# Adaptive-layer-norm block: modulation as column-tiled row matmuls with a picking matmul, first rows of x loaded first, later layer norms' statistics in the loop

## The edit

Order of loads: the first rows of `x` come ahead of the two modulation weights `wm0` and `wm1`, and the rotation tables ahead of the second rows of `x`.

Modulation: a part was 16 products with `wm` as the 128 x 128 stationary operand and 4 moving columns (first two parts), or 4 products that accumulate into 4 rows, each with 512 moving columns (other four parts). Now every part has 4 stationary columns and 512 moving ones; in the first two parts the four slices k of the contraction write to output partitions 32k to 32k+3 without accumulating, are copied by ACT, and a matmul against the 0/1 matrix `pick` sums and turns them. In the other four parts each part has its own 32 partitions and accumulates over k there; one copy and four full transposes follow instead of four copies and sixteen small transposes. VectorE clears `p_t` and makes `pick` at the start.

Layer norms: statistics of sequence 1 stay ahead of the first rotation, its inverse root and normalisation go between the rotations. Statistics, inverse root and normalisation of sequences 2 and 3 go from the prologue and from group HKV-1 into group HKV-2, which is now written out after the loop (its last two tiles in group HKV-1). On GpSimd the scaling of the rotation tables moves from behind the six weight splits to behind the second.

```diff
--- before.py
+++ after.py
@@ -159,7 +159,8 @@
         wm = [over(f"wm{j}", room, [P, KT, D])
               for j, room in enumerate(["q0_hi", "q0_lo", "q1_hi", "q1_lo", "wo_s_hi", "wo_s_lo"])]
 
-        mod_rows = [over(f"mod_rows{i}", room, [B, 2, D]) for i, room in enumerate(["pT_hi", "pT_lo"])]
+        mod_rows, mod2_rows_kept = over("mod_rows", "pT_hi", [P, 2, D]), over("mod2_rows_kept", "pT_lo", [P, D])
+        pick = sb("pick", [P, B])
 
 
 
@@ -202,6 +203,8 @@
         x_loaded = [sem(f"x_loaded{i}") for i in range(B)]
         wqkv_loaded, wo_loaded = sem("wqkv_loaded"), sem("wo_loaded")
         c_turned, c_exped, cT_ready = sem("c_turned"), sem("c_exped"), sem("cT_ready")
+        rows_cleared, pick_ready = sem("rows_cleared"), sem("pick_ready")
+        mod_rows_ready, mod_kept = sem("mod_rows_ready"), sem("mod_kept")
         mod_ready, mod_copied = sem("mod_ready"), sem("mod_copied")
         dve_chain = sem("dve_chain")
         x_normed, acc_zeroed = sem("x_normed"), sem("acc_zeroed")
@@ -285,8 +288,9 @@
 
 
         def groups(eng, emit):
-            with eng.Fori(0, HKV - 1) as G:
+            with eng.Fori(0, HKV - 2) as G:
                 emit(G, 0)
+            emit(HKV - 2, 0, norm=True)
             emit(HKV - 1, 0, ln=True)
             with eng.Fori(HKV, NG - 1) as G:
                 emit(G, 1)
@@ -313,9 +317,9 @@
             def _(sp):
                 sp.dma_start(c_row[:, :], c).then_inc(c_loaded, 16)
                 sp.dma_start(tab[:, 2 * S + 4 * P:], tables[:, 2 * S + 4 * P:]).then_inc(ident_loaded, 16)
+                sp.dma_start(acc[:, 0:QB, :], x_rows[:, 0:QB, :]).then_inc(x_loaded[0], 16)
                 for j in range(2):
                     sp.dma_start(wm[j][:, :, :], wmod_k[:, :, j, :]).then_inc(wm_loaded[j], 16)
-                sp.dma_start(acc[:, 0:QB, :], x_rows[:, 0:QB, :]).then_inc(x_loaded[0], 16)
 
                 def load_qkv(g):
                     sp.dma_start(wq_in[:, :, :], wq_g[:, :, g, :]).then_inc(wqkv_loaded, 16)
@@ -326,8 +330,8 @@
                     sp.dma_start(wo_in[:, :, :], wo_g[:, g, :, :]).then_inc(wo_loaded, 16)
 
                 load_qkv(0)
+                sp.dma_start(tab[:, 0:2 * S + 4 * P], tables[:, 0:2 * S + 4 * P]).then_inc(tab_loaded, 16)
                 sp.dma_start(acc[:, QB:2 * QB, :], x_rows[:, QB:2 * QB, :]).then_inc(x_loaded[1], 16)
-                sp.dma_start(tab[:, 0:2 * S + 4 * P], tables[:, 0:2 * S + 4 * P]).then_inc(tab_loaded, 16)
                 load_wo(0)
                 for j in range(2, 6):
                     sp.dma_start(wm[j][:, :, :], wmod_k[:, :, j, :]).then_inc(wm2_loaded, 16)
@@ -337,7 +341,7 @@
                 def reload_x(b):
                     sp.dma_start(xr[:, b * QB:(b + 1) * QB, :], x_rows[:, b * QB:(b + 1) * QB, :]).then_inc(x_loaded[b], 16)
 
-                def group(G, half, ln=False, last=False):
+                def group(G, half, norm=False, ln=False, last=False):
                     if last:
 
                         sp.wait_ge(w_split, G * PIECES + QKV_PIECES)
@@ -381,15 +385,20 @@
                     mm = pe.transpose(p_w[:, k * B:(k + 1) * B], c_row[:, k * P:(k + 1) * P], ident[0:B, 0:B])
                 mm.then_inc(c_turned, 1)
 
-                pe.wait_ge(cT_ready, 1)
-                for j in range(2):
+                def mod_partials(j):
+
                     pe.wait_ge(wm_loaded[j], 16)
+                    for k in range(KT):
+                        mm = pe.matmul(p_t[32 * k:32 * k + B, j, :], cT[:, k, :], wm[j][:, k, :], start=True, stop=True)
+                    mm.then_inc(mod_rows_ready, 1)
+
+                def mod_columns(j):
+
+                    pe.wait_ge(mod_kept, j + 1)
                     for n in range(KT):
-                        for k in range(KT):
-                            at = (j * KT + n) * B
-                            mm = pe.matmul(p_o[:, at:at + B], wm[j][:, k, n * P:(n + 1) * P], cT[:, k, :],
-                                           start=(k == 0), stop=(k == KT - 1))
-                mm.then_inc(mod_ready, 1)
+                        at = (j * KT + n) * B
+                        mm = pe.matmul(p_o[:, at:at + B], mod_rows[:, j, n * P:(n + 1) * P], pick[:, :], start=True, stop=True)
+                    mm.then_inc(mod_ready, 1)
 
                 def turn_rows(n, b, k, dst):
 
@@ -442,8 +451,17 @@
                         mm = pe.transpose(p_t[:, 0, h * P:(h + 1) * P], probs[:, h, :], ident)
                     mm.then_inc(turned, 1)
 
-                for n in range(KT):
-                    turn_rows(n, 0, n, ring[n % 2])
+                pe.wait_ge(cT_ready, 1)
+                pe.wait_ge(rows_cleared, 1)
+                mod_partials(0)
+                turn_rows(0, 0, 0, ring[0])
+                turn_rows(1, 0, 1, ring[1])
+                mod_partials(1)
+                pe.wait_ge(pick_ready, 1)
+                mod_columns(0)
+                mod_columns(1)
+                turn_rows(2, 0, 2, ring[0])
+                turn_rows(3, 0, 3, ring[1])
                 pe.wait_ge(h_done, KT)
                 for m in range(len(PROJ) * MM):
                     n = KT + m // MM
@@ -454,21 +472,19 @@
                 scores(0, 0, 0, 0)
 
                 pe.wait_ge(wm2_loaded, 64)
-                for i, (j, dst) in enumerate(zip(MOD2, (p_o, p_w, p_t[:, 0, :], p_t[:, 1, :]))):
-                    for k in range(KT):
-                        mm = pe.matmul(dst[0:B, :], cT[:, k, :], wm[j][:, k, :], start=(k == 0), stop=(k == KT - 1))
-                    mm.then_inc(mod2_rows, 1)
-                for i in range(len(MOD2)):
-                    pe.wait_ge(mod2_kept, i + 1)
-                    for k in range(KT):
-                        at = (i * KT + k) * B
-                        mm = pe.transpose(p_o[:, at:at + B], mod_rows[i // 2][:, i % 2, k * P:(k + 1) * P], ident[0:B, 0:B])
+                for k in range(KT):
+                    for i, j in enumerate(MOD2):
+                        mm = pe.matmul(p_t[32 * i:32 * i + B, 1, :], cT[:, k, :], wm[j][:, k, :], start=(k == 0), stop=(k == KT - 1))
+                mm.then_inc(mod2_rows, 1)
+                pe.wait_ge(mod2_kept, 1)
+                for k in range(KT):
+                    mm = pe.transpose(p_o[:, k * P:(k + 1) * P], mod2_rows_kept[:, k * P:(k + 1) * P], ident)
                 mm.then_inc(mod2_ready, 1)
+                turn_probs(0, start=True)
                 pe.wait_ge(mod2_copied, 3)
-                turn_probs(0, start=True)
                 pe.wait_ge(h_done, PAIR * KT)
 
-                def group(G, half, ln=False, last=False):
+                def group(G, half, norm=False, ln=False, last=False):
                     for b in range(PAIR):
                         past = past_ln(G, half, b, ln)
                         idle = last and b == 1
@@ -673,6 +689,9 @@
                         weight_hi(qkv_hi[i])
 
                 wo_hi, qkv_hi = split_pieces(0)
+                for j in range(2):
+                    act.wait_ge(mod_rows_ready, j + 1)
+                    nc.scalar.copy(mod_rows[:, j, :], p_t[:, j, :]).then_inc(mod_kept, 1)
                 act.wait_ge(wqkv_loaded, 48)
                 for piece in qkv_hi:
                     weight_hi(piece)
@@ -687,12 +706,11 @@
                 for k in range(KT):
                     rows_hi(rows_at(1) + k, KT + k, 1, k)
                 exps(0)
-                for i, src in enumerate((p_o, p_w, p_t[:, 0, :], p_t[:, 1, :])):
-                    act.wait_ge(mod2_rows, i + 1)
-                    nc.scalar.copy(mod_rows[i // 2][:, i % 2, :], src[0:B, :]).then_inc(mod2_kept, 1)
+                act.wait_ge(mod2_rows, 1)
+                nc.scalar.copy(mod2_rows_kept[:, :], p_t[:, 1, :]).then_inc(mod2_kept, 1)
                 probs_hi(0)
 
-                def group(G, half, ln=False, last=False):
+                def group(G, half, norm=False, ln=False, last=False):
                     for b in range(PAIR):
                         past = past_ln(G, half, b, ln)
                         idle = last and b == 1
@@ -806,6 +824,10 @@
             @block.vector
             def _(dve):
 
+                nc.vector.memset(p_t[:, :, :], 0.0).then_inc(rows_cleared, 1)
+                dve.wait_ge(ident_loaded, 16)
+                nc.vector.tensor_reduce(pick[:, :], ident.rearrange("p (k q) -> p q k", k=KT)[:, 0:B, :], AX.X,
+                                        ALU.add).then_inc(pick_ready, 1)
                 dve.wait_ge(c_exped, 1)
                 chain = [0]
 
@@ -820,11 +842,17 @@
                 nc.vector.tensor_tensor(cT[:, :, :], p_w[:, 0:KT * B].rearrange("p (k b) -> p k b", b=B),
                                         c_exp[:, :].rearrange("p (k b) -> p k b", b=B), ALU.mult).then_inc(cT_ready, 1)
 
-                def row_stats(lo, hi):
+                def stats_of(lo, hi):
                     for t in range(lo, hi):
                         if t % QB == 0:
```

(47 more changed lines are left out.)

## The program it belongs to

```python
mod = (_silu(L0_c) @ L0_wmod).reshape(L0_c.shape[0], 6, 1, -1)
sa, ca, ga, sb, cb, gb = (mod[:, 0], mod[:, 1], mod[:, 2], mod[:, 3], mod[:, 4], mod[:, 5])
ga = (2 * (ga >= 0) - 1) * jnp.maximum(jnp.abs(ga), 0.25)
gb = (2 * (gb >= 0) - 1) * jnp.maximum(jnp.abs(gb), 0.25)
h = _layernorm(x, axis=-1) * (1 + ca) + sa
x = x + ga * _L0_attn_ref(h, L0_attn_wq, L0_attn_wk, L0_attn_wv, L0_attn_wo)
h = _layernorm(x, axis=-1) * (1 + cb) + sb
x = x + gb * _L0_ffn_ref(h, L0_ffn_W_base, L0_ffn_b_base, L0_ffn_W_router, L0_ffn_A, L0_ffn_B)
```

## Where the time went without the edit

| | |
|---|---|
| time, median of 3 | 1556.99 us (1552.45 to 1557.22) |
| the profiled execution: its own time, its span | 1552.57 us, 1550.9 us |
| busy share PE, PEld, DVE, ACT, POOL | 94%, 77%, 70%, 51%, 53% |
| mean granted TensorE clock | 0.986 |
| chain that ended last, by engine | PE 65%, DVE 13%, issue 8%, POOL 6%, ACT 6% |
| DMA | 64.09 MB, 41 GB/s over the span |

### Its profile

The page is one execution under the profiler, slowest core; times in us unless marked ns, Lnnn a source line. Parts: engine busy times, 40 slices in busy tenths (PEclk is TensorE's granted clock), DMA queues, the critical chain, the costliest instruction groups (busy, mean ns, idle before and its releaser), DMA issues.

```text
span 1550.9 us, 23552 instructions
## 1 busy us (share of the span) xinstructions
PE 1452.3 (94%) x7376; PEld 1195.0 (77%) x7376; DVE 1085.6 (70%) x1786; ACT 794.6 (51%) x2109; POOL 817.1 (53%) x701
## 2 busy tenths in 40 slices
PE   5899999999999999998999999999999999987687
PEld 5488888888888888877788888888888888865565
DVE  6767666766676766777676677667766766677784
ACT  1355555555555555555555555555555555543231
POOL 2555455545455556456555555564554555456354
PEclk9999999999999999999999999999999999997799
DMA  9101010100101010101001010101010101110011
GB/s 355 50 28 42 27 41 27 41 27 18 50 0 41 27 41 27 41 28 41 28 8 61 0 41 27 41 27 41 27 41 27 41 27 41 55 61 1 1 54 54
DMA packets 48811, 64.09 MB, mean 41 GB/s; under 512 B 5756, under 2 KB 22268, under 8 KB 48776
## 3 DMA queue, kind: packets, MB, share of 16 engines
q1 hardware_dynamic: 48776, 63.67, 12.6%
HBM read 59.47 MB, written 4.19 MB: 41 GB/s over the span
## 4 chain that ended last, share of the span: by engine, by line
PE 65%; DVE 13%; issue 8%; POOL 6%; ACT 6%; DMA 1%; DVEq 0%; POOLq 0%; SPq 0%; ACTq 0%
PE ring L417 21%; PE p_w L530 17%; PE p_s L431 11%; PE p_o L510 5%; POOL kT_lo L1198 3%; PE p_o L518 3%; DVE p_s L877 3%; PE p_t L442 3%; POOL swap L1194 3%; ACT p_s L658 3%; DVE nmax L879 2%; DVE v_lo L1008 1%; ACT swap L645 1%; ACT swap L644 1%; PE ring L481 1%
## 5 line engine op out<-in xcount | busy, mean ns | idle before, releaser
L417 PE MATMUL ring<-hT,wq_s_hi 128*128 128x512 f32 x1024 | 324.6, 394 | 4.2 <-DVE hT L939 3.2
L1194 POOL TENSOR_TENSOR swap<-swap,tab 128x512 f32<-128x512 f32 x129 | 168.1, 1303 | 270.0 <-ACT swap L645 270.0
L658 ACT ACTIVATE p_s<-p_s,nmax 128x128 f32<-128x128 f32 x512 | 174.4, 341 | 175.4 <-DVE nmax L879 175.4
L868 DVE TENSOR_TENSOR rot<-rot,swap 128x512 f32<-128x512 f32 x160 | 182.5, 1141 | 74.1 <-POOL swap L1194 68.8
L417 PEld LDWEIGHTS ring<-hT,wq_s_hi 128*128 128x128 f32 x1024 | 189.5, 190 | 42.3 <-DVE hT L939 3.6
L530 PE MATMUL p_w<-wo_s_hi,oT_hi 128*128 128x512 f32 x512 | 214.3, 419 | 1.1 <-DVE oT_lo L929 1.1
L530 PE MATMUL p_w<-wo_s_hi,oT_lo 128*128 128x512 f32 x512 | 202.9, 396 | 0.0
L530 PE MATMUL p_w<-wo_s_lo,oT_hi 128*128 128x512 f32 x512 | 201.6, 394 | 0.0
L417 PE MATMUL ring<-hT,wq_s_lo 128*128 128x512 f32 x512 | 200.5, 392 | 0.0
L649 ACT CAST q_hi<-rot 128x512 fp32r<-128x512 f32 x128 | 79.6, 622 | 191.8 <-DVE rot L868 191.0
L1212 POOL TENSOR_TENSOR wo_s_lo<-wo_in,wo_s_hi 128x512 fp32r<-128x512 f32 x64 | 81.4, 1292 | 172.9 <-ACT wo_s_hi L652 172.9
(11 more groups left out here) (215 smaller groups left out, 3354.5 us busy)
## 6 DMA issues: line engine op xcount, KB each, us to landing
wq_in<-in_L_attn_wq SPq DMA_DIRECT2D x16, 1024.0 KB, 5.6
wo_in<-in_L_attn_wo SPq DMA_DIRECT2D x16, 1024.0 KB, 5.3
wm<-in_L_wmod SPq DMA_DIRECT2D x6, 1024.0 KB, 13.6
acc<-in_L_attn_x SPq DMA_DIRECT2D x4, 1024.0 KB, 12.8
wk_in<-in_L_attn_wk SPq DMA_DIRECT2D x16, 256.0 KB, 5.9
wv_in<-in_L_attn_wv SPq DMA_DIRECT2D x16, 256.0 KB, 6.4
xr<-in_L_attn_x SPq DMA_DIRECT2D x4, 1024.0 KB, 6.6
out<-rot SPq DMA_DIRECT2D x8, 256.0 KB, 2.0
```

Of the source, the lines that this page charges most:

```text
L417: mm = pe.matmul(dst[:, :], lhs, hT[b_next][rhs][:, k, :], start=(at == 0), stop=(at == MM - 1))
L658: nc.scalar.activation(p_s[:, h, 0:P], p_s[:, h, 0:P], ACT.Exp, bias=nmax[:, h:h + 1], accum_out=rsum[:, h:h + 1]).then_inc(exped, 1)
L868: nc.vector.tensor_tensor(rot[par][:, :], rot[par][:, :], swap[par][:, :], ALU.add).then_inc(rope_sum, 1)
L1194: nc.gpsimd.tensor_tensor(swap[par][:, :], swap[par][:, :], sin, ALU.mult).then_inc(sin_done, 1)
```

## A guess before measuring

TensorE was taken to bound the loop (busy 98.11 of 100 us), with two latency stretches setting its start. Savings of 5 + 9 + 1 = 15 us (7 without overlap) gave 1542 us, range 1534 to 1552.

## On the chip

The edit hardly moved the run time (-0.37%).

The changed kernel takes 1549.05 us (median of 7, 1547.98 to 1556.49) against 1555.75 us (median of 7, 1552.45 to 1558.14): ratio 0.9963, 95% interval 0.9948 to 0.9979. It is 6.7 us faster where 15 us were forecast. The profiled execution took 1549.86 us.

The account below looks back on a forecast made before the run.

Parts of the forecast that it names:

- the first stretch: Prologue start, VectorE waiting for the first rows of x until 12.74 us; about 5 us gained there should reach the end.
- Loading x first saves 5.5 us: Start of the prologue: x, loaded ahead of two modulation weights, should land near 7 us instead of 12.74, saving 5.5 us.
- About 5 us of the first stretch reaches the end: Prologue up to modulation's start: savings of 5.5 and 5 us, less picking (3 to 5) and sequence 1's inverse root (1 to 2).
- Sequence 1's inverse root and normalisation between the rotations: Prologue rotations: sequence 1's inverse root entering them was forecast to cost 1 to 2 us.
- The later modulation's stretch shortens by 9 us if four column groups overlap: Late prologue: row matmuls fall from 13.8 to 3.5 us and statistics leave; 9 us saved, 1 without overlap; overlap two in three.
- Both halves of that step: Later modulation: column groups overlapping, and VectorE's 9 us of statistics leaving; together 9 us saved, without overlap 1.
- VectorE, 70% busy, has room in HKV-2, for a cost of 1 us: Loop group HKV-2: VectorE, 70% busy, takes the moved work at a cost of 1 us.
- HKV-1 recovers 2 us: Loop group HKV-1: of 7 us of busy PE lost against the stretch before, 2 us are recovered.
- The strongest way to slower that was named: Later modulation and HKV-2: column groups serialise and VectorE's 14 us of moved work all stalls TensorE; about 1565 us; slower 0.04.

## Review

### Why the prediction failed by half

The main cause: the change shortens the prologue by 8.54 us and group HKV-1 (the last of the first pair) by 4.89 us, and gives 9.03 us back in group HKV-2 ahead of it, where the moved statistics and inverse root make TensorE wait and lose its clock. At the start of the last half group it is 4.84 us ahead in the profiled executions; the medians differ by 6.7 us (1549.05 against 1555.75). The forecast was 15: of its terms the first stretch gave nothing in place of 5, HKV-2 cost 9 in place of 1, and HKV-1 gave 5 in place of 2, which hid part of the miss.

- **Loading x first saves 5.5 us: right, and it lasts.** x lands 5.40 us earlier (7.34 against 12.74). With x behind the modulation weights again and all else as changed, the loop started 4.05 us later.
- **About 5 us of the first stretch reaches the end: wrong.** Modulation did start 5.77 us earlier, inside what was forecast, but the later modulation's matmuls started no earlier than before (62.42 against 61.90 us). The lead was 3.99 us at the first projection matmul, 1.11 at the copy of `vT` behind the rotations, and then gone. Three terms were too small. Sequence 1's inverse root and normalisation between the rotations were priced at 1 to 2 us; put back in front of the rotations, they let the copy of `vT` start 3.0 us and the loop 2.72 us earlier, in one execution each. The split of `hT` on VectorE, which now ran beside GpSimd's weight splits (2.50 us for its last two operations), had no price; 1.8 us of the lead went between modulation and the first projection. And no price was set for TensorE's clock: in the changed kernel it was granted 0.71 between 55 and 62 us, the half level of 1.2 GHz for part of it, where the kernel before had 1.00, so the same 12 score records took 2.45 us in place of 1.29. TensorE had waited 2.46 us for VectorE up to 43.20 us and 2.17 us up to 57.26; but the kernel before waited 2.29 us at the second place without a fall, so what tips it stays open.
- **The later modulation's stretch shortens by 9 us if four column groups overlap: right.** From its first matmul to the loop it took 6.86 us in place of 15.92, 9.06 less. The matmuls alone took 4.76 us where 3.5 had been put, as the first three of their eight steps took 0.8 us each, with the clock at 0.50 between 60 and 64 us, and the others 0.43. The Trainium skill, TensorEngine Tiling (Array Packing), Key Properties, says that different tiles can load weights and multiply in parallel; the trace agrees, with four weight loads every 0.43 us where there was one. Both halves of that step were needed, as forecast: with the statistics back in the prologue the loop started at 75.07 in place of 69.28, and with the four parts issued one after another at 74.22.
- **VectorE, 70% busy, has room in HKV-2, for a cost of 1 us: wrong, and the largest miss.** HKV-2 took 9.03 us more. The statistics, two at a time, cost 1.07 us of it over four row tiles. Aggregation and inverse root, 7.06 us in one piece, stood ahead of the next row tile's folding; TensorE waited 4.9 us for the rotation behind it, and ran at a granted clock of 0.79 for the 10 us that followed. With the statistics, inverse root and normalisation out of this group, HKV-2 was back at 41.57 us a half, though its code stayed written out, so fetching new code is not the cause. With the same work spread into blocks of 1.6 to 3.1 us, HKV-2 still took 90.4 of 92.2 us, and TensorE waited 0.6 to 2.0 us behind each of them. A mean load of 70% is idle time in short pieces between waits: in the first half of HKV-2 before the change, VectorE's idle time of 12.2 us lay in 18 pieces of over 0.15 us, the longest of 1.47. That only blocks of about such a length are nearly free fits these runs, but no run searched for the limit.
- **GpSimd lengthens the chain.** Three of the inverse root's tiny operations took 1.2 us in place of 0.17, each for as long as a GpSimd instruction ran beside it. The Trainium skill, SBUF — State Buffer, "SBUF: two separate sides", says that VectorE (in a fast mode, or with two inputs from SBUF) and GpSimd share a port pair that whichever starts first holds for its whole instruction; the rows agree with it, with starts and ends within 0.15 us of each other. That adds about 3 us to a chain of fifteen tiny operations.
- **HKV-1 recovers 2 us: too small.** It recovered 4.89. Its waits of 6.1 us for the low half of `v`, behind four normalisations on VectorE in each half, fell to 0.5. With these normalisations put back there the waits were 6.1 us again, so moving them is the cause.
- **The strongest way to slower that was named (about 1565 us: the column groups serialise, and all 14 us of VectorE's moved work stalls TensorE in HKV-2) did not come**, because the groups overlap; but of its second half 9 of the 14 us did come, and the sum had 1.

What stays open: 2.04 us that the profiled execution of the changed kernel lost behind the start of the last half group. The code there is the same; in seven executions that stretch took 171.26 to 174.50 us, and the clock in the last 103 us was 0.91 after against 0.93 before. The new order of the rotation tables, in the loads and on GpSimd, was not tried by itself. Whether HKV-2 can take all the moved work without a loss was not tried.

### What to carry to other kernels

Before moving work from an engine's idle prologue into a loop bound by another engine, look for the longest piece of idle time in one iteration, not for the busy share: a chain longer than that piece can stall the loop by nearly its excess (4.9 us for a chain of 7.06 here), and the stall can cost clock on top. Where the work stands counts too: two blocks of 2.46 us made TensorE wait 1.99 us behind one row tile and 0.58 behind the next. Small row matmuls that share no output partitions should be issued turn about over the column groups, since the order alone decided between 4.76 and 9.90 us here. A lead won at the start of a prologue is worth only what is left of it at the point where the loop starts, so measure it there.

### What the hardware showed that was not expected

Column groups overlap even when the four parts of the later modulation are issued one after another: 9.90 us for 32 records, where the kernel before, with all of them in one column group (output partitions 0 to 3), took 13.8 us. The last matmuls of one part ran beside the first ones of the next (3, 2, 2 and 1 weight loads per 0.43 us).

The granted clock of TensorE differed between kernels over the same matmuls: the 12 score records ahead of the later modulation took 1.29 us at a clock of 1.00 before and 2.45 us after, behind waits of much the same length (2.29 and 2.17 us). With sequence 1 normalised ahead of the rotations they took 2.45 us too, behind a wait of 2.29 us, so the length of that one wait does not decide it.
